# Context of the attention stage divided and split once per tile, over 16 heads, in place of twice over 8

## The chip, the cores and the metric

One NeuronCore of a Trainium2 chip runs the whole program. The metric is the device time of one execution in microseconds (us), as the median of three runs. Engines are named as in the profile: PE (TensorE matmul), PEld (TensorE weight load), DVE (VectorE), ACT (ScalarE), POOL (GpSimd), SP (SyncE).

## What is computed

Two residual blocks over `x` of shape (2, 2048, 512). The first is cross attention with 16 heads of 32 columns over a context of 77 rows; the second, which the change does not touch, is a soft decision tree of depth 8 with 256 leaves.

```python
x = x + _L0_xattn_ref(_layernorm(x), ctx_1024, ctx_1024, W_Q, b_Q, W_K, b_K, W_V, b_V, W_O, b_O)
x = x + _L0_ffn_ref(_layernorm(x), Wq, routers, leaf_keys, leaf_values, Wout_w, Wout_b)

def _L0_xattn_ref(x_q, x_k, x_v, W_Q, b_Q, W_K, b_K, W_V, b_V, W_O, b_O):
    ...
    scores = jnp.einsum('bhld,bhsd->bhls', Q, K) / jnp.sqrt(jnp.float32(dk))
    attn = jax.nn.softmax(scores, axis=-1)
    ctx = jnp.einsum('bhls,bhsd->bhld', attn, V)
    ctx = ctx.transpose(0, 2, 1, 3).reshape(B, L, H * dk)
    return ctx @ W_O + b_O
```

## The kernel before

**Tiles.** The 4096 rows of `x` are 32 tiles of 128 rows, one row per partition. Each tile goes through the attention stage in three consecutive turns of a software pipeline; after all tiles of it, the tree stage runs over pairs of tiles. A matrix product in full precision is made of three fp16 products (`PASSES`: high by high, low by high, high by low), so each operand is split: a high half (an fp16 copy, on ACT or DVE) and a low half (the operand less its high half, on POOL or DVE).

**A turn.** `body(i, ...)` of each engine, for i from -2 to 33, holds the work of that engine in one turn, in four steps g = 0 to 3 (four heads each). The order on each engine is written out by hand there; engines meet by semaphores only (`wait(engine, semaphore, count)`, and `.then_inc`). Turns 2 to 15 and 18 to 29 are hardware loops of two turns per pass (`iterations_a`), the others are unrolled. Turn i computes scores and softmax of tile i, and finishes tile i-1:

- PE, step 0: `scores(i,0)`, `probs_T(i-1,3)` (line 394), `pv(i-1,2)` (line 406), `project(i-2,[2,3])` (line 455), `x_T(i+1)`. Step 1: `scores(i,1)`, `probs_T(i,0)`, `pv(i-1,3)`, `q_chunks(i+1,[0,1])` (line 430). Step 2: `scores(i,2)`, `probs_T(i,1)`, `pv(i,0)`, `q_chunks(i+1,[2])`, `ctx_T(i-1,0)` (line 443), `q_chunks(i+1,[3])`, `ctx_T(i-1,1)`. Step 3: `scores(i,3)`, `probs_T(i,2)`, `pv(i,1)`, `project(i-1,[0,1])`.
- DVE: in each step `row_max` (line 766) and `less_max` (line 774), `probs_low` (line 780); in step 0 also `residual(i-2)` (line 814), in step 1 `stats`, in step 3 `q_bias(i+1)` (line 802), which waits for the last of `q_chunks`.
- ACT: `exp` (line 1028), `probs_high` (line 1034), the copies out of PSUM and the high halves.
- POOL: low halves, and the reciprocal root of the layer norm.

**The path of the context.** The `pv` matmuls leave, for each head, 32 columns of unnormalised context and one column of the sum of its probabilities in PSUM: heads 0 to 7 in bank 4 (`pv` of g = 0 and 1), heads 8 to 15 in bank 5 (g = 2 and 3). From there the context of a tile goes through four engines, in two halves of 256 columns: `inverse_sums` (DVE, line 789: reciprocal of the sums), `context` (DVE, line 795: times that reciprocal, into `cx`), `ctx_high` (ACT, line 1040: high half, into `cxh`), `ctx_low` (POOL, line 1214: low half), `ctx_T` (PE, line 443: four transposes for each half). Half 0 is divided in step 0 of the next turn and half 1 in step 1; the transposes of both follow in step 2, one on either side of the last chunk of the query product. The waits of the two ends, in units of halves:

```python
            def ctx_T(i, half):
                wait(pe, cxl_done, 2 * i + half + 1)
...
                if g % 2 == 0:
                    wait(pe, cx_done, 2 * i + g // 2 - 1)
```

The second stands ahead of `pv` of g = 0 and g = 2: PE may write a bank again once the context of the tile before has been read from it.

Of the kernel before, what the change touches and what calls it, by code (L numbers as in the profile page):

```python
# [22 lines left out]
ALU = mybir.AluOpType  # L23
# [3 lines left out]
P = 128  # L27
# [24 lines left out]
def build(nc, x, ctxT, W_Q, b_Q, W_K, b_K, W_V, b_V, W_O, b_O, Wq, routersT, leafvT, WoutT, Wout_b,  # L52
          eye, eye16, ones_cols, out):
    ctx = ExitStack()
    with ctx:
# [123 lines left out]
        def wait(eng, s, v):  # L179

            if not isinstance(v, int) or v > 0:
                eng.wait_ge(s, v)
# [22 lines left out]
        def o_bank(half):  # L205
            return bank[:, 4 + half, 0:H // 2 * VW]
# [28 lines left out]
        def has(i, *offs):  # L235

            return not isinstance(i, int) or all(0 <= i + o < NT for o in offs)
# [88 lines left out]
        def _(pe):  # L326
# [70 lines left out]
            def pv(i, g, b):  # L397
                n = 4 * i + g
                wait(pe, pTh_done, n + 1)
                wait(pe, pTl_done, n + 1)  # L400
                if g % 2 == 0:
                    wait(pe, cx_done, 2 * i + g // 2 - 1)
                for c in range(RC):
                    at = ((g % 2) * HG + c) * VW
                    for a, w in PASSES:
                        mm = nc.tensor.matmul(  # L406
                            o_bank(g // 2)[:, at:at + 2 * VW], pT[0:CR, n2(g), a, c * P:(c + 1) * P],
                            vd[0:CR, c, b, w, g, :, :], start=(g % 2 == 0 and c == 0 and a == w == 0),
                            stop=(g % 2 == 1 and c == RC - 1 and w == 1), skip_group_check=True)
                mm.then_inc(pv_mm, 1)  # L410
# [22 lines left out]
                    mm.then_inc(q_mm, 1)  # L433

            def ctx_T(i, half):
                wait(pe, cxl_done, 2 * i + half + 1)
                if half == 0:

                    wait(pe, xT_ready, min(i + 3, NT) if isinstance(i, int) else i + 3)
                for a in range(2):  # L440
                    for k in range(half * KC // 2, (half + 1) * KC // 2):
                        at = (a * KC + k) * P
                        mm = nc.tensor.transpose(tr_bank[:, at:at + P], cxh[:, a, k * P:(k + 1) * P], ident16[:])
                if half == 1:
                    mm.then_inc(cxT_mm, 1)
# [14 lines left out]
            def body(i, par, b, b_before):  # L460
# [5 lines left out]
                if isinstance(i, int) and i == NT:  # L466

                    b_x_T(0)
                    project(i - 2, [2, 3])
                    probs_T(i - 1, 3)  # L470
                    pv(i - 1, 2, b_before)
                    b_logits(0, 0, [0])
                    pv(i - 1, 3, b_before)
                    b_logits(0, 0, [1])
                    pe.wait_ge(cx_done, 2 * NT)
                    leaf_values(1, [0, 1])
                    ctx_T(i - 1, 0)
                    ctx_T(i - 1, 1)
                    project(i - 1, [0, 1, 2, 3])
                    b_x_T(1)  # L480
                    leaf_values(1, [2, 3])
                    return
# [146 lines left out]
        def _(dve):  # L629
# [150 lines left out]
                nc.vector.tensor_tensor(pT[0:CR, g % 2, 1, :], pT_bank(g % 2), pT[0:CR, g % 2, 0, :],  # L780
                                        ALU.subtract).then_inc(pTl_done, 1)

            def ctx_of(half):
                return o_bank(half).rearrange("p (h v) -> p h v", v=VW)

            def inverse_sums(i, half):
                n = 2 * i + half
                wait(dve, pv_mm, 2 * n + 2)
                nc.vector.reciprocal(rden[:, half, :], ctx_of(half)[:, :, DK]).then_inc(rden_done, 1)

            def context(i, half):
                n = 2 * i + half
                wait(dve, rden_done, n + 1)
                wait(dve, cxl_done, n - 1)
                nc.vector.tensor_tensor(cx[:, half * (D // 2):(half + 1) * (D // 2)].rearrange("p (h v) -> p h v", v=DK),
                                        ctx_of(half)[:, :, 0:DK], rden[:, half, :].unsqueeze(2).to_broadcast([P, H // 2, DK]),
                                        ALU.mult).then_inc(cx_done, 1)

            def q_bias(i):
                wait(dve, q_mm, i + 1)  # L800
# [16 lines left out]
            def body(i, par, b, b_before):  # L817
# [3 lines left out]
                for g in range(NG):  # L821
# [28 lines left out]
                        q_high(i + 1, 1 - par, 1)  # L850
                    if isinstance(i, int) and i == -1 and g == 3:
                        values_low(1)
                    if g < 2 and has(i, -1):
                        inverse_sums(i - 1, g)
                    if has(i, 0):
                        less_max(i, g)
                    if g == 2 and has(i, 2):
                        aggregate(i + 2)
                    if g == 0 and has(i, -1):
                        probs_low(i - 1, 3)  # L860
                        context(i - 1, 0)
                    if g == 3 and has(i, 2) and not (isinstance(i, int) and i == -1):
                        normalise(i + 2)
                    if g == 3 and isinstance(i, int) and i == NT - 2:
# [3 lines left out]
                    if g == 0 and has(i, -2) and not (isinstance(i, int) and i > NT):  # L868
                        residual(i - 2)
                    if g == 1 and has(i, -1):  # L870
                        context(i - 1, 1)
                    if g == 1 and has(i, 2):
                        stats(i + 2)
                    if isinstance(i, int) and (i, g) == (1, 1):
# [109 lines left out]
        def _(act):  # L984
# [48 lines left out]
                wait(act, pv_mm, n - 1)  # L1033
                nc.scalar.activation(pT[0:CR, g % 2, 0, :], pT_bank(g % 2), ACT.Copy).then_inc(pTh_done, 1)  # L1034

            def ctx_high(i, half):
                cols = slice(half * (D // 2), (half + 1) * (D // 2))
                wait(act, cx_done, 2 * i + half + 1)
                wait(act, cxT_mm, i)
                nc.scalar.activation(cxh[:, 0, cols], cx[:, cols], ACT.Copy).then_inc(cxh_done, 1)  # L1040

            def ctx_T_out(i):
                wait(act, cxT_mm, i + 1)
# [9 lines left out]
            def body(i, par, b, b_before):  # L1053
                for g in range(NG):
                    if isinstance(i, int) and i == -1 and g == 2:
                        keys(0)
                        high_half(V_, vh[:, 0, 0, :], vf[:, 0, :], rows=S).then_inc(hi_set[V_], 1)
                        x_high(i + 2)
                        high_half(V_, vh[:, 1, 0, :], vf[:, 1, :], rows=S).then_inc(hi_set[V_], 1)
                    if isinstance(i, int) and i == 0 and g == 2:  # L1060
                        act.wait_ge(g_mm, 1)
                        nc.scalar.activation(gf, bank[:, 4:6, :].rearrange("p a (m n) -> p (a m) n", m=2)[:, :, 0:NI],
                                             ACT.Copy).then_inc(gf_done, 1)
                    if g == 1 and has(i, 1):
                        x_T_out(i + 1)
                    if g == 2 and has(i, -1):
                        ctx_high(i - 1, 1)
                    if g == 3 and has(i, -1):
                        ctx_T_out(i - 1)
                    if g == 3 and isinstance(i, int) and i == NT - 1:  # L1070
                        act.wait_ge(lv_mm, 1)
                        act.wait_ge(hi_set[G_], KC)
                        nc.scalar.activation(lv_f(0), bank[:, 7, :].rearrange("p (a n) -> p a n", a=2), ACT.Copy).then_inc(lv_copied, 1)
                    if isinstance(i, int) and (i, g) == (NT, 0):
                        b_x_T_out(0)
                    if g == 0 and has(i, -1):
                        probs_high(i - 1, 3)
                    if g > 0 and has(i, 0):
                        probs_high(i, g - 1)
                    if has(i, 0):  # L1080
                        exp(i, g)
                    if g == 0 and has(i, -1):
                        ctx_high(i - 1, 0)
                    if isinstance(i, int) and i == TPB + 1:
                        high_half(G_, g_s[:, 0, g, 0:NI], gf[:, g, :]).then_inc(hi_set[G_], 1)
                    if isinstance(i, int) and (i, g) == (NT - 2, 3):
                        b_x_high(0, 0)
                    if isinstance(i, int) and (i, g) == (NT - 1, 1):
                        b_x_high(0, 1)
                    if isinstance(i, int) and (i, g) == (NT, 2):  # L1090
                        for t in range(2):
                            b_x_normalise(1, t)
                            b_x_high(1, t)
                    if g == 3 and has(i, 2) and not (isinstance(i, int) and i == -1):
                        x_high(i + 2)
                    if isinstance(i, int) and (i, g) == (0, 0):
                        keys(1)
                    if isinstance(i, int) and (i, g) in ((0, 3), (1, 0), (1, 1), (1, 2)):
                        output_weights(NG * i + g - 3)
# [64 lines left out]
        def _(pool):  # L1164
# [43 lines left out]
                wait(pool, xn_done, i + 1)  # L1208
                nc.gpsimd.tensor_tensor(tile_of_x(i), tile_of_x(i), bo_r[:], ALU.add).then_inc(xb_done, 1)

            def ctx_low(i, half):
                cols = slice(half * (D // 2), (half + 1) * (D // 2))
                wait(pool, cxh_done, 2 * i + half + 1)
                nc.gpsimd.tensor_tensor(cxh[:, 1, cols], cx[:, cols], cxh[:, 0, cols], ALU.subtract).then_inc(cxl_done, 1)  # L1214

            def body(i, par, b, b_before):
                if has(i, -1):
                    ctx_low(i - 1, 0)
                if has(i, -1):
                    ctx_low(i - 1, 1)  # L1220
                if isinstance(i, int) and i == 1:
                    output_weights_low([2])
                if has(i, 2):
# [88 lines left out]
```

## Time and profile before

| | us |
|---|---|
| median of 3 runs | 566.27 (566.12 to 568.61) |
| the profiled execution: its time | 567.18 |
| the profiled execution: its span, first to last instruction | 565.2 |
| busy in the span: PE / PEld / DVE / ACT / POOL | 496.4 / 372.8 / 479.0 / 337.6 / 300.5 |
| mean granted TensorE clock, as a share of full speed | 0.958 |

The first 50 us or so load and split the weights. The attention turns follow, until about 403 us, and then the tree stage. A busy time is that of an engine's instructions, so an engine can be the limit with gaps in it, and an engine that is nearly always busy can still be ahead of the one that others wait for: which wait ends last is told by the chain of waits and the timeline.

### The profile page before, as it was taken

To read this page: it belongs to the slowest core of one execution; us is meant where nothing else is said; L and a number is where in the kernel's file an instruction comes from. 1 tells how busy PE (TensorE), PEld (TensorE's weight loads), DVE (VectorE), ACT (ScalarE), POOL (GpSimd) and SP (SyncE) were. 2 spreads that over 40 slices of the span, in tenths; PEclk is the share of its full clock that TensorE was granted. 3 is DMA by queue.
4 is the path that set the end of the run, shared out by engine and by line. 5 is a ranking of instruction groups with operands and counts; after the bars stand their busy time and mean duration, and the time that the engine had idled before them with its cause. 6 is when DMAs were issued, how large, how long until landed. Compare 5 with 4: busy or idle time off the path is not lost.

```text
span 565.2 us, 15849 instructions
## 1 busy us (share of the span) xinstructions
PE 496.4 (88%) x5426; PEld 372.8 (66%) x5426; DVE 479.0 (85%) x1033; ACT 337.6 (60%) x610; POOL 300.5 (53%) x405
## 2 busy tenths in 40 slices
PE   4669699999999999999999999999968778667796
PEld 4257577877877887777787788786645455544562
DVE  2476798989989889999998998999488999999985
ACT  1235566656656666666665666666666766566662
POOL 5214566455455555555545555555676757566550
PEclk9789699999999999999999999999997898997999
DMA  8904920000000000000000000000000101011013
GB/s 286 347 3 95 415 73 2 0 0 0 0 0 0 0 0 0 2 2 2 0 0 0 0 0 0 0 0 2 2 1 1 75 39 75 37 66 45 37 74 150
DMA packets 16244, 25.90 MB, mean 46 GB/s; under 512 B 6283, under 2 KB 9995, under 8 KB 15320
## 3 DMA queue, kind: packets, MB, share of 16 engines
q1 hardware_dynamic: 15928, 25.53, 12.5%
q8 instruction: 17, 0.28, 0.2%
q14 instruction: 11, 0.09, 0.0%
q10 hardware_dynamic: 288, 0.00, 0.0%
HBM read 16.83 MB, written 8.39 MB: 45 GB/s over the span
## 4 chain that ended last, share of the span: by engine, by line
PE 49%; DVE 30%; issue 11%; ACT 5%; DMA 2%; DVEq 1%; SPq 1%; POOL 1%; ACTq 0%; POOLq 0%
PE bank L430 15%; DVE wv_f L953 11%; PE bank L455 7%; PE bank L394 6%; PE bank L406 5%; PE bank L381 5%; DVE cT L802 4%; DVE df L774 3%; ACT pr L1028 3%; DVE st L919 2%; PE bank L419 2%; DVE wk_f L935 2%; PE bank L604 2%; DMA ident<-in_eye 2%; PE bank L576 2%
## 5 line engine op out<-in xcount | busy, mean ns | idle before, releaser
L1028 ACT ACTIVATE pr<-df,dq 128x308 f32<-128x308 f32 x128 | 70.7, 553 | 74.2 <-DVE df L774 74.1
L430 PE MATMUL bank<-xT,wq_s 128*128 128x128 f16 x1536 | 102.3, 220 | 1.8 <-ACT xT L1022 1.7
L455 PE MATMUL bank<-wo_s,v_room 128*128 128x512 f16 x384 | 93.2, 379 | 1.2 <-ACT v_room L1045 1.1
L430 PEld LDWEIGHTS bank<-xT,wq_s 128*128 128x128 f16 x1536 | 89.3, 98 | 2.4 <-ACT xT L1022 1.3
L953 DVE TENSOR_TENSOR wv_f<-wv_f 128x8 f32<-128x8 f32 (+6 forms) x112 | 81.7, 729 | 3.9
L1214 POOL TENSOR_TENSOR cxh<-cx,cxh 128x256 f16<-128x256 f32 x64 | 43.2, 675 | 65.7 <-ACT cxh L1040 65.6
L381 PE MATMUL bank<-kd,qT 128*128 128x308 f16 x384 | 72.4, 298 | 4.5 <-DVE kd L694 3.9
L1034 ACT ACTIVATE pT<-bank 103x384 f16<-103x384 f32 x128 | 62.8, 491 | 21.6 <-PE bank L394 15.5
L394 PE MATMUL bank<-ident,pr 128*103 128x128 f32 x384 | 65.4, 280 | 10.9 <-ACT pr L1028 10.7
L604 PE MATMUL bank<-lv_s,v_room 128*128 128x512 f16 x192 | 51.3, 424 | 24.9 <-DVE wk_f L935 23.2
L780 DVE TENSOR_TENSOR pT<-bank,pT 103x384 f16<-103x384 f32 x128 | 69.4, 542 | 4.3 <-ACT pT L1034 4.1
L1201 POOL TENSOR_TENSOR qT<-cT,qT 128x256 f16<-128x256 f32 x64 | 43.4, 679 | 47.5 <-DVE qT L809 47.5
L394 PEld LDWEIGHTS bank<-ident,pr 128*103 128x103 f32 x384 | 51.4, 170 | 24.2 <-ACT pr L1028 12.6
L766 DVE TENSOR_REDUCE mx<-bank 128x4 f32<-128x308 f32 x128 | 60.0, 469 | 6.4 <-PE bank L381 6.1
L774 DVE TENSOR_TENSOR df<-bank,mx 128x308 f32<-128x308 f32 x128 | 59.5, 465 | 3.7
L406 PE MATMUL bank<-vd,pT 103*128 103x66 f16 x1152 | 56.4, 194 | 0.0
L406 PEld LDWEIGHTS bank<-vd,pT 103*128 103x128 f16 x1152 | 50.5, 98 | 6.4 <-issue 5.2
L1205 POOL TENSOR_TENSOR xnh<-xn,xnh 128x512 f16<-128x512 f32 x32 | 37.7, 1177 | 31.4 <-ACT xnh L1017 31.4
L455 PEld LDWEIGHTS bank<-wo_s,v_room 128*128 128x128 f16 x384 | 33.1, 97 | 32.2 <-ACT v_room L1045 1.2
L604 PEld LDWEIGHTS bank<-lv_s,v_room 128*128 128x128 f16 x192 | 19.3, 106 | 50.9 <-DVE wk_f L935 19.6
L576 PE MATMUL bank<-g_s,xT 128*128 128x255 f16 x384 | 47.9, 284 | 4.4 <-ACT xT L1116 4.4
L381 PEld LDWEIGHTS bank<-kd,qT 128*128 128x128 f16 x384 | 33.7, 99 | 18.0 <-DVE kd L694 4.0
(106 smaller groups left out, 881.7 us busy)
## 6 DMA issues: line engine op xcount, KB each, us to landing
out_x<-wk_f SPq DMA_DIRECT2D x15, 512.0 KB, 2.6
xs<-in_x SPq DMA_DIRECT2D x7, 1024.0 KB, 10.9
wk_f<-in_W_K SPq DMA_DIRECT2D x4, 256.0 KB, 4.7
wq_f<-in_W_Q SPq DMA_DIRECT2D x1, 1024.0 KB, 7.9
wv_f<-in_W_V SPq DMA_DIRECT2D x1, 1024.0 KB, 9.5
xs<-in_x SPq DMA_DIRECT2D x2, 512.0 KB, 10.4
wo_f<-in_W_O SPq DMA_DIRECT2D x1, 1024.0 KB, 12.4
fq_f<-in_Wq SPq DMA_DIRECT2D x1, 1024.0 KB, 12.1
```

Of the source, the lines that this page charges most:

```text
L381: mm = nc.tensor.matmul(s_bank(n2(g)), qT[:, par, a, g, :], kd[:, b, w, g, :], start=(a == w == 0), stop=(w == 1))
L394: mm = nc.tensor.transpose(pT_bank(n2(g))[:, c * P:(c + 1) * P], pr[:, n2(g), c * CR:(c + 1) * CR], ident[:])
L406: mm = nc.tensor.matmul(o_bank(g // 2)[:, at:at + 2 * VW], pT[0:CR, n2(g), a, c * P:(c + 1) * P], vd[0:CR, c, b, w, g, :, :], start=(g % 2 ...
L430: mm = nc.tensor.matmul(qw_bank[:, m * P:(m + 1) * P], wq_s[:, w, k, m * P:(m + 1) * P], xT[:, 0, at:at + P], start=(n == k == 0), stop=(n ...
L455: mm = nc.tensor.matmul(qw_bank, cxT[:, at:at + P], wo_s[:, w, k, :], start=(k == a == w == 0), stop=(k == KC - 1 and w == 1))
L604: mm = nc.tensor.matmul(bank[:, at_bank + t, :], lT[:, at:at + P], lv_s[:, w, c, :], start=(c == a == w == 0), stop=(c == LC - 1 and w == 1))
L766: nc.vector.tensor_reduce(mx[:, g % 2, :], s_of(g), AX_X, ALU.max).then_inc(max_done, 1)
L774: nc.vector.tensor_tensor(df[:, g % 2, :].rearrange("p (h s) -> p h s", h=HG), s_of(g), mx[:, g % 2, :].unsqueeze(2).to_broadcast([P, HG, ...
L780: nc.vector.tensor_tensor(pT[0:CR, g % 2, 1, :], pT_bank(g % 2), pT[0:CR, g % 2, 0, :], ALU.subtract).then_inc(pTl_done, 1)
L953: nc.vector.tensor_tensor(dst[:, :, 0:2 * n].rearrange("p t (n s) -> p t n s", s=2), src[:, :, 0:n].unsqueeze(3).to_broadcast([P, 2, n, 2] ...
L1028: nc.scalar.activation(pr[:, g % 2, 0:GS], df[:, g % 2, :], ACT.Exp, scale=dq[:, DQ_EXP:DQ_EXP + 1]).then_inc(exp_done, 1)
L1034: nc.scalar.activation(pT[0:CR, g % 2, 0, :], pT_bank(g % 2), ACT.Copy).then_inc(pTh_done, 1)
```

## The change

The division and the split of the context are made once for each tile over all 512 columns. On DVE one reciprocal of 16 sums and one product of 512 columns stand in step 1, where those of half 1 stood, and step 0 has neither. ACT has one `ctx_high` of 512 columns, at the place of the second; POOL one `ctx_low` of 512 columns at the head of its turn. All counts on the way are in tiles. On PE, both calls of `ctx_T` now wait for the low half of the whole tile, and `pv` waits for the context of the tile before at g = 0 only, for both banks.

```diff
             def pv(i, g, b):
...
-                if g % 2 == 0:
-                    wait(pe, cx_done, 2 * i + g // 2 - 1)
+                if g == 0:
+                    wait(pe, cx_done, i)
...
             def ctx_T(i, half):
-                wait(pe, cxl_done, 2 * i + half + 1)
+                wait(pe, cxl_done, i + 1)
...
-                    pe.wait_ge(cx_done, 2 * NT)
+                    pe.wait_ge(cx_done, NT)
...
-            def inverse_sums(i, half):
-                n = 2 * i + half
-                wait(dve, pv_mm, 2 * n + 2)
-                nc.vector.reciprocal(rden[:, half, :], ctx_of(half)[:, :, DK]).then_inc(rden_done, 1)
-
-            def context(i, half):
-                n = 2 * i + half
-                wait(dve, rden_done, n + 1)
-                wait(dve, cxl_done, n - 1)
-                nc.vector.tensor_tensor(cx[:, half * (D // 2):(half + 1) * (D // 2)].rearrange("p (h v) -> p h v", v=DK),
-                                        ctx_of(half)[:, :, 0:DK], rden[:, half, :].unsqueeze(2).to_broadcast([P, H // 2, DK]),
-                                        ALU.mult).then_inc(cx_done, 1)
+            ctx_of = bank[:, 4:6, 0:H // 2 * VW].rearrange("p a (h v) -> p a h v", v=VW)
+
+            def inverse_sums(i):
+                wait(dve, pv_mm, 4 * i + 4)
+                nc.vector.reciprocal(rden[:], ctx_of[:, :, :, DK]).then_inc(rden_done, 1)
+
+            def context(i):
+                wait(dve, rden_done, i + 1)
+                wait(dve, cxl_done, i)
+                nc.vector.tensor_tensor(cx[:].rearrange("p (a h v) -> p a h v", a=2, v=DK), ctx_of[:, :, :, 0:DK],
+                                        rden[:].unsqueeze(3).to_broadcast([P, 2, H // 2, DK]), ALU.mult).then_inc(cx_done, 1)
...
-            def ctx_high(i, half):
-                cols = slice(half * (D // 2), (half + 1) * (D // 2))
-                wait(act, cx_done, 2 * i + half + 1)
+            def ctx_high(i):
+                wait(act, cx_done, i + 1)
                 wait(act, cxT_mm, i)
-                nc.scalar.activation(cxh[:, 0, cols], cx[:, cols], ACT.Copy).then_inc(cxh_done, 1)
+                nc.scalar.activation(cxh[:, 0, :], cx[:], ACT.Copy).then_inc(cxh_done, 1)
...
-            def ctx_low(i, half):
-                cols = slice(half * (D // 2), (half + 1) * (D // 2))
-                wait(pool, cxh_done, 2 * i + half + 1)
-                nc.gpsimd.tensor_tensor(cxh[:, 1, cols], cx[:, cols], cxh[:, 0, cols], ALU.subtract).then_inc(cxl_done, 1)
+            def ctx_low(i):
+                wait(pool, cxh_done, i + 1)
+                nc.gpsimd.tensor_tensor(cxh[:, 1, :], cx[:], cxh[:, 0, :], ALU.subtract).then_inc(cxl_done, 1)
```

On DVE, steps 0 and 1 of a turn read before the change as follows (`mx`, `df`: row maximum and scores less it; `pT`: low half of the transposed probabilities; `rden`: reciprocal of the sums; `cx`: the context; `xs`: the residual).

```order
L766 TENSOR_REDUCE mx<-bank 128x4 [waits s_mm]
L789 RECIPROCAL rden<-bank 128x8 [waits pv_mm]
L774 TENSOR_TENSOR df<-bank,mx 128x308 [waits exp_done,max_done]
L780 TENSOR_TENSOR pT<-bank,pT 103x384 [waits pTh_done]
L795 TENSOR_TENSOR cx<-bank,rden 128x256 [waits cxl_done,rden_done]
L814 SCALAR_TENSOR_TENSOR xs<-bank,dq,xs 128x512 [waits xb_done,wo_mm]
L766 TENSOR_REDUCE mx<-bank 128x4 [waits s_mm]
L789 RECIPROCAL rden<-bank 128x8 [waits pv_mm]
L774 TENSOR_TENSOR df<-bank,mx 128x308 [waits exp_done,max_done]
L780 TENSOR_TENSOR pT<-bank,pT 103x384 [waits pTh_done]
L795 TENSOR_TENSOR cx<-bank,rden 128x256 [waits cxl_done,rden_done]
```

And with the change, from `probs_low` of step 0 on:

```order
L780 TENSOR_TENSOR pT<-bank,pT 103x384 [waits pTh_done]
L810 ISA [waits xb_done,wo_mm]
L810 SCALAR_TENSOR_TENSOR xs<-bank,dq,xs 128x512
L182 REGISTER_ALU
L766 TENSOR_REDUCE mx<-bank 128x4 [waits s_mm]
L787 RECIPROCAL rden<-bank 128x16 [waits pv_mm]
L774 TENSOR_TENSOR df<-bank,mx 128x308 [waits exp_done,max_done]
L780 TENSOR_TENSOR pT<-bank,pT 103x384 [waits pTh_done]
L792 TENSOR_TENSOR cx<-bank,rden 128x512 [waits cxl_done,rden_done]
```

The reciprocal and the product of step 0 are gone, and those of step 1 are twice as wide, at the same place.

On ACT, from the `exp` of step 0 to that of step 2, before (`pr`: exponentials; `cxh`: halves of the context; `xT`: copy of the transposed input; `pT`: high half of the transposed probabilities):

```order
L1028 ACTIVATE pr<-df,dq 128x308 [waits pT_mm]
L182 ISA
L1040 ACTIVATE cxh<-cx 128x256 [waits cxT_mm,cx_done]
L1022 ACTIVATE xT<-bank 128x512 [waits q_mm,xT_mm]
L1034 ACTIVATE pT<-bank 103x384 [waits pv_mm,pT_mm]
L182 REGISTER_ALU
L1028 ACTIVATE pr<-df,dq 128x308 [waits pT_mm,sub_done]
L182 REGISTER_ALU
L1040 ACTIVATE cxh<-cx 128x256 [waits cxT_mm,cx_done]
L1034 ACTIVATE pT<-bank 103x384 [waits pv_mm,pT_mm]
```

And with the change:

```order
L1023 ACTIVATE pr<-df,dq 128x308 [waits pT_mm]
L1017 ACTIVATE xT<-bank 128x512 [waits q_mm,xT_mm]
L1029 ACTIVATE pT<-bank 103x384 [waits pv_mm,pT_mm]
L182 REGISTER_ALU
L1023 ACTIVATE pr<-df,dq 128x308 [waits pT_mm,sub_done]
L1034 ACTIVATE cxh<-cx 128x512 [waits cxT_mm,cx_done]
L1029 ACTIVATE pT<-bank 103x384 [waits pv_mm,pT_mm]
```

The first `ctx_high` is gone, and the second is twice as wide, ahead of the same `probs_high`.

On PE, step 2 with the change, where the order of the matmuls is that of before:

```order
L406 MATMUL bank<-vd,pT 128x66 [waits cx_done,pTl_done,pTh_done]
L406 MATMUL bank<-vd,pT 128x66 x8
L430 MATMUL bank<-xT,wq_s 128x128 x12
L443 MATMUL bank<-ident,cxh 128x128 [waits xT_ready,cxl_done]
L443 MATMUL bank<-ident,cxh 128x128 x3
L430 MATMUL bank<-xT,wq_s 128x128 x12
L443 MATMUL bank<-ident,cxh 128x128 [waits cxl_done]
```

Nothing moved here, but the first wait for `cxl_done` now asks for all 512 columns.

## Rows read from the trace of the kernel before

**Rows 1.** Table by stretches: window, busy (instructions) of each engine, PEclk, DMA share, GB/s.

```profile
260.00:300.00 40.00, 39.12 (x522) 31.71 (x520) 35.75 (x85) 24.95 (x48) 20.88 (x31) 1.00 0.00 0
```

**Rows 2.** Chain of waits, 286.5 to 301.5 us: start, us, what.

```profile
297.05 0.68 PE bank L430 x12
...
299.69 0.48 DVE df L774
...
300.80 0.57 PE bank L394 x3
```

**Rows 3.** Timeline of one turn: start, us, engine, line, operation, [idle before it].

```profile
293.37 0.44 PE L406 MATMUL bank<-vd,pT 103*128 103x66 f16 x9
...
293.85 0.21 DVE L789 RECIPROCAL rden<-bank 128x8 f32<-128x8 f32 x1
...
294.79 0.41 DVE L795 TENSOR_TENSOR cx<-bank,rden 128x256 f32<-128x256 f32 x1
...
295.24 0.42 ACT L1040 ACTIVATE cxh<-cx 128x256 f16<-128x256 f32 x1 [0.24 <-DVE cx L795]
...
295.60 0.42 PEld L406 LDWEIGHTS bank<-vd,pT 103*128 103x128 f16 x9
...
295.73 0.67 POOL L1214 TENSOR_TENSOR cxh<-cx,cxh 128x256 f16<-128x256 f32 x1 [2.06 <-ACT cxh L1040]
...
296.66 0.39 PE L443 MATMUL bank<-ident,cxh 128*128 128x128 f16 x4
...
297.86 0.69 DVE L802 TENSOR_TENSOR cT<-bank,bq_c 128x512 f32<-128x512 f32 x1 [0.54 <-PE bank L430]
```

**Rows 4.** Groups by line, whole span: count, busy us, mean ns, idle before.

```profile
L1214 POOL TENSOR_TENSOR cxh<-cx,cxh 128x256 f16<-128x256 f32 x64 | 43.2, 675 | 65.7 <-ACT cxh L1040 65.6
...
L1205 POOL TENSOR_TENSOR xnh<-xn,xnh 128x512 f16<-128x512 f32 x32 | 37.7, 1177 | 31.4 <-ACT xnh L1017 31.4
...
L1040 ACT ACTIVATE cxh<-cx 128x256 f16<-128x256 f32 x64 | 26.6, 416 | 14.3 <-DVE cx L795 14.3
L795 DVE TENSOR_TENSOR cx<-bank,rden 128x256 f32<-128x256 f32 x64 | 26.5, 415 | 0.0
...
L802 DVE TENSOR_TENSOR cT<-bank,bq_c 128x512 f32<-128x512 f32 x32 | 22.1, 690 | 15.4 <-PE bank L430 15.4
...
L1017 ACT ACTIVATE xnh<-xn 128x512 f16<-128x512 f32 x32 | 20.2, 630 | 6.1 <-DVE xn L758 3.6
...
L789 DVE RECIPROCAL rden<-bank 128x8 f32<-128x8 f32 x64 | 12.8, 200 | 4.4 <-PE bank L406 1.0
```

**Rows 5.** Timeline of DVE, line 802, in turns 2 and 30.

```profile
81.27 0.69 DVE L802 TENSOR_TENSOR cT<-bank,bq_c 128x512 f32<-128x512 f32 x1 [0.54 <-PE bank L430]
...
384.07 0.66 DVE L802 TENSOR_TENSOR cT<-bank,bq_c 128x512 f32<-128x512 f32 x1
```

**Rows 6.** Timeline of turn 1.

```profile
65.42 0.41 DVE L795 TENSOR_TENSOR cx<-bank,rden 128x256 f32<-128x256 f32 x1
...
69.17 0.39 PE L443 MATMUL bank<-ident,cxh 128*128 128x128 f16 x4
```

**Rows 7.** Timeline of turn 31.

```profile
391.59 0.41 DVE L795 TENSOR_TENSOR cx<-bank,rden 128x256 f32<-128x256 f32 x1
...
392.70 0.67 POOL L1214 TENSOR_TENSOR cxh<-cx,cxh 128x256 f16<-128x256 f32 x1 [2.67 <-ACT cxh L1040]
...
393.43 0.40 PE L443 MATMUL bank<-ident,cxh 128*128 128x128 f16 x4 [0.41 <-POOL cxh L1214]
```

**Rows 8.** Timeline of turn 32, the last of the attention stage.

```profile
402.66 0.42 DVE L795 TENSOR_TENSOR cx<-bank,rden 128x256 f32<-128x256 f32 x1
...
403.44 0.80 ACT L1105 ACTIVATE xn<-xs,shift,rstd 128x512 f32<-128x512 f32 x1
...
405.13 0.61 PE L443 MATMUL bank<-ident,cxh 128*128 128x128 f16 x8
```

**Rows 9.** Table by stretches, a piece of the tree stage, columns as in rows 1.

```profile
455.00:460.00 5.00, 3.42 (x28) 1.85 (x26) 4.86 (x10) 4.12 (x7) 3.48 (x6) 1.00 0.26 105
```

More of the change, by code:

```diff
@@ L781, in probs_low @@
                                         ALU.subtract).then_inc(pTl_done, 1)
-            def ctx_of(half):
-                return o_bank(half).rearrange("p (h v) -> p h v", v=VW)
-            def inverse_sums(i, half):
-                n = 2 * i + half
-                wait(dve, pv_mm, 2 * n + 2)
-                nc.vector.reciprocal(rden[:, half, :], ctx_of(half)[:, :, DK]).then_inc(rden_done, 1)
-            def context(i, half):
-                n = 2 * i + half
-                wait(dve, rden_done, n + 1)
-                wait(dve, cxl_done, n - 1)
-                nc.vector.tensor_tensor(cx[:, half * (D // 2):(half + 1) * (D // 2)].rearrange("p (h v) -> p h v", v=DK),
-                                        ctx_of(half)[:, :, 0:DK], rden[:, half, :].unsqueeze(2).to_broadcast([P, H // 2, DK]),
-                                        ALU.mult).then_inc(cx_done, 1)
+            ctx_of = bank[:, 4:6, 0:H // 2 * VW].rearrange("p a (h v) -> p a h v", v=VW)
[7 more added lines that the diff above has]
+                                        rden[:].unsqueeze(3).to_broadcast([P, 2, H // 2, DK]), ALU.mult).then_inc(cx_done, 1)
             def q_bias(i):
@@ L852, in body @@
                         values_low(1)
-                    if g < 2 and has(i, -1):
-                        inverse_sums(i - 1, g)
+                    if g == 1 and has(i, -1):
+                        inverse_sums(i - 1)
                     if has(i, 0):
@@ L860, in body @@
                         probs_low(i - 1, 3)
-                        context(i - 1, 0)
                     if g == 3 and has(i, 2) and not (isinstance(i, int) and i == -1):
@@ L870, in body @@
                     if g == 1 and has(i, -1):
-                        context(i - 1, 1)
+                        context(i - 1)
                     if g == 1 and has(i, 2):
@@ L1066, in body @@
                     if g == 2 and has(i, -1):
-                        ctx_high(i - 1, 1)
+                        ctx_high(i - 1)
                     if g == 3 and has(i, -1):
@@ L1081, in body @@
                         exp(i, g)
-                    if g == 0 and has(i, -1):
-                        ctx_high(i - 1, 0)
                     if isinstance(i, int) and i == TPB + 1:
@@ L1209, in x_bias @@
                 nc.gpsimd.tensor_tensor(tile_of_x(i), tile_of_x(i), bo_r[:], ALU.add).then_inc(xb_done, 1)
-            def ctx_low(i, half):
-                cols = slice(half * (D // 2), (half + 1) * (D // 2))
-                wait(pool, cxh_done, 2 * i + half + 1)
-                nc.gpsimd.tensor_tensor(cxh[:, 1, cols], cx[:, cols], cxh[:, 0, cols], ALU.subtract).then_inc(cxl_done, 1)
+            def ctx_low(i):
+                wait(pool, cxh_done, i + 1)
+                nc.gpsimd.tensor_tensor(cxh[:, 1, :], cx[:], cxh[:, 0, :], ALU.subtract).then_inc(cxl_done, 1)
             def body(i, par, b, b_before):
                 if has(i, -1):
-                    ctx_low(i - 1, 0)
-                if has(i, -1):
-                    ctx_low(i - 1, 1)
+                    ctx_low(i - 1)
                 if isinstance(i, int) and i == 1:
```

## The prediction
> **What bounds the kernel now.** I read the table by stretches first, then the chain of waits, then the timeline of one turn. The table [rows 1] shows that PE works 39.12 us of 40 in the middle of the attention stage, at full granted clock (1.00, which is 2.4 GHz), while DVE works 35.75. Both are nearly full, so shares don't decide it. The turns are even: `q_bias`, line 802, stands once in each, and from turn 2 to turn 30 there are 28 spacings [rows 5], (384.07 - 81.27) / 28 = 10.81 us each.
>
> The chain of waits [rows 2] shows how a turn closes. PE's last chunk of the query product (line 430, 12 matmuls, at 297.05) releases `q_bias` on DVE; DVE goes on to `less_max` of step 3 (line 774, 299.69), ACT to its `exp`, and PE takes that up with `probs_T` (line 394, 300.80). From there PE runs without a break to the next last chunk. So whatever delays the last chunk delays the whole turn by as much. The timeline agrees: DVE sat idle 0.54 us ahead of line 802, waiting for PE [rows 3]. DVE is ahead of PE at that point and not behind it.
>
> The transposes `ctx_T` of half 0 (line 443) stand on PE right ahead of that last chunk. Before the change they need only half 0 of the context, which was divided in step 0, long before.
>
> **What is removed.** For each tile one reciprocal (0.20 us) and, as 256 columns took 0.415 us and 512 will be seen to take 0.69, 2 x 0.415 - 0.69 = 0.14 us of product [rows 4]; together 0.34 us of DVE in a turn, if the wider reciprocal costs no more than the narrow one. I count this as nothing, because DVE ends up waiting for PE ahead of line 802 in any case; what it would be worth if that cover were gone is rival A. ACT saves 2 x 0.416 - 0.63 = 0.20 us and POOL 2 x 0.675 - 1.18 = 0.17 us in a turn; both engines wait for `cx` or `cxh` here [rows 3, 4], so this is nothing either. The wait for `cx_done` at `pv` of g = 2 goes away; it asked for a context that had been read most of a turn before, and never held PE. It can save at most the handling of one wait, which I bound by the shortest handover that I use below, 0.06 us, or 29 x 0.06 = 1.7 us in all, and take as nothing.
>
> **What is moved.** `pv` of g = 0 now waits for the whole context of the tile before. PE loads its first weights at 295.60; the wide product would start where that of half 1 does, at 294.79, and end at 294.79 + 0.69 = 295.48 [rows 3, 4]. That is 0.12 us in time. If it were late, the loss would fall into the longer wait that follows on the same engine, so it adds nothing.
>
> **What is added.** Both calls of `ctx_T` now need the low half of all 512 columns. That comes out of a chain of three instructions which starts no earlier than that of half 1 did. The reciprocal in step 1 starts at 293.85, 0.04 us after the end of `pv(i-1,3)` on PE (293.37 + 0.44 = 293.81), so PE releases it, and a freer DVE does not make it earlier [rows 3]. Each of the three has a row of the same shape in this very stage [rows 4], and each handover a pair of rows:
>
> - product, PSUM to SBUF, 128x512 with a broadcast operand: 0.69 (line 802)
> - to ACT: 295.24 - (294.79 + 0.41) = 0.04 [rows 3]
> - high half, 128x512 fp32 to fp16: 0.63 (line 1017)
> - to POOL: 295.73 - (295.24 + 0.42) = 0.07 [rows 3]
> - low half, 128x512: 1.18 (line 1205)
> - to PE: 393.43 - (392.70 + 0.67) = 0.06 [rows 7]
>
> The sum is 2.67 us from the start of the product to the first transpose. Before, the first transpose came at 296.66, 1.87 us after the start of that product [rows 3]. So PE arrives 0.80 us early and stands still, with the last query chunk, the other transposes and `scores(i,3)` queued behind it; DVE waits for the chunk, and everything on the closing chain comes 0.80 us later. I find nothing later in the turn that could give it back: the chunk is on the chain, and so is all that follows.
>
> The upper end for the unknown lengths is that a wide instruction takes as long as both narrow ones: 0.83 + 0.83 + 1.35 and the same handovers, 3.18 us, a stall of 1.31. The lower end is the value taken less 0.06 for the wait that is gone. I take 0.80, since the rows of the same shape are the nearest.
>
> How many turns: from 2 to 30 there are 29, 29 x 0.80 = 23.2 us. In turn 1 ACT and POOL are busy with weights, and the first transpose comes 69.17 - 65.42 = 3.75 us after the product of half 1 started [rows 6]; 2.67 us fit with a microsecond to spare, so nothing. In turn 31 there is no query chunk; the transposes of half 1 already wait for POOL, and start at 393.43. Now all eight start at 391.59 + 2.67 = 394.26, 0.83 later, and eight take 0.61 against 0.40 for four [rows 7, 8]: 1.0 us. In turn 32 the product would start about 0.1 before 402.66, as half 0 no longer stands ahead of it; the transposes come at 402.56 + 2.67 = 405.2, about where they were (405.13), but ACT's first normalisation for the tree stage (line 1105, at 403.44) now stands behind a high half that ends at 402.56 + 0.69 + 0.04 + 0.63 = 403.92 [rows 4, 8]. I take 0.4 us.
>
> **Sum:** 23.2 + 1.0 + 0.4 = 24.6 us, on the profiled execution's own 567.18 us: 591.8. That execution lies 0.9 us above the median of the runs shown, 566.27, from which it would be 590.9. Forecast: **591 us**, 4.4% slower. About 0.5% (2.8 us) is what a measurement of this kernel can tell from no change.
>
> **Rivals.**
>
> A, faster: DVE sets the pace, and what it saves counts. 31 tiles x 0.34 = 10.5 us, 556 us. For it: DVE is busy 35.75 us of 40 [rows 1]. Against it: the 0.54 us that DVE waits for PE in each turn [rows 3]. It would decide only if the widened chain were ready when PE arrives, within 1.87 us and not 2.67, so that the three instructions took 1.70 us and not 2.50. The Trainium skill ("VectorE: DVE Perf Modes", the section on the TRN2 errata and the fixed extra latency per instruction) speaks for this side: "a single large tile pays it once; many small tiles pay it per-tile", and it advises tiles of 512 elements or more. The rows agree on the fixed part, since 0.69 is less than 2 x 0.415 [rows 4]; by that rule alone the sum would be 556, and by the rows on who waits for whom it is 591. Chance 0.04, a quarter of which ends within 0.5%.
>
> B, the stall partly absorbed: if the 0.54 us that DVE idles ahead of line 802 were slack of the turn, only 0.80 - 0.54 = 0.26 us would be left of the stall, 29 x 0.26 + 1.4 = 8.9 us, 576 us. For it: that idle time is there in each turn. Against it: it is a wait for the very chunk that the stall delays [rows 2, 3], so it grows with the stall. Chance 0.07, of which 0.02 within 0.5%.
>
> C, the wide instructions are as dear as two narrow ones, POOL's above all, which works beside a DVE that is nearly full: 29 x 1.31 + 2.4 = 40.4 us, 607 us (turns 31 and 32 lose 0.5 us more each than above). Against it: line 1205 works in the same stage beside the same DVE at 1.18 us [rows 4]. Chance 0.08.
>
> D, a stall in each turn brings PE's granted clock down to half (1.2 GHz): the 12 matmuls after it would take 0.68 us more [rows 2], at least 29 x 0.68 = 19.7 us on top, over 611 us. Against it: a stretch of the tree stage in which PE works 3.42 us of 5 shows a granted clock of 1.00 [rows 9]; with the stall PE would work some 0.9 of the time. Chance 0.02.
>
> **How the numbers follow.** The forecast has 0.79. The range goes half way to B below, (591 + 576) / 2 = 583, and half way to C above, (591 + 607) / 2 = 599: **583 to 599 us**. Faster: 0.03, from A. Within 0.5%: 0.01 from A and 0.02 from B, 0.03. Slower: the rest, 0.94.
>
> **What would show it.** Right: in turns 2 to 30 PE is idle ahead of line 443 by about 0.8 us each, released by POOL, some 23 us in the table of waits, where 0.4 us stood once before; `q_bias` is spaced 11.6 us; the product takes 0.69 us, ACT's high half 0.63, POOL's low half 1.18; DVE's busy time falls by about 10 us, and its idle time ahead of `q_bias` grows to about 1.3 us; the clock stays 1.00; the tree stage is as long as before. Wrong: spacing of 10.8 us or less and no idle time at line 443 (A), a stall with a shorter closing chain behind it (B), rows of 0.83 or 1.35 us (C), a clock below 1.00 in the turns (D).

## The result

| | before | after |
|---|---|---|
| time, us, median of 4 runs | 567.44 (566.12 to 568.61) | 591.80 (590.03 to 593.39) |
| the profiled execution: time / span, us | 567.18 / 565.2 | 592.38 / 590.4 |
| spacing of the query bias on DVE, turns 2 to 30, us | 10.81 | 11.57 |
| busy in the span, us: PE / DVE / ACT / POOL | 496.4 / 479.0 / 337.6 / 300.5 | 503.0 / 475.6 / 328.8 / 294.1 |

The ratio is 1.0421, with a 95% interval of 1.0392 to 1.0450: the change makes the kernel slower by 4.2%, and DVE, ACT and POOL all work less than before.

The table by stretches, with the columns of [rows 1], in the middle of the attention stage after the change:

```profile
260.00:300.00 40.00, 37.23 (x477) 29.23 (x478) 33.65 (x75) 22.68 (x43) 19.28 (x23) 1.00 0.00 1
```

PE works 37.2 us of 40 in place of 39.1 [rows 1], at the same full clock. DVE has fallen from 35.8 to 33.7, so it has more idle time than before and is not the engine that fills up. The timeline of one turn, to be laid beside [rows 3]:

```profile
297.97 0.44 PE L406 MATMUL bank<-vd,pT 103*128 103x66 f16 x9
...
298.45 0.26 DVE L787 RECIPROCAL rden<-bank 128x16 f32<-128x16 f32 x1
...
299.42 0.68 DVE L792 TENSOR_TENSOR cx<-bank,rden 128x512 f32<-128x512 f32 x1
...
300.13 0.63 ACT L1034 ACTIVATE cxh<-cx 128x512 f16<-128x512 f32 x1 [0.50 <-DVE cx L792]
...
300.83 1.16 POOL L1205 TENSOR_TENSOR cxh<-cx,cxh 128x512 f16<-128x512 f32 x1 [3.09 <-ACT cxh L1034]
...
302.05 0.40 PE L443 MATMUL bank<-ident,cxh 128*128 128x128 f16 x4 [0.63 <-POOL cxh L1205]
...
302.28 0.83 PE L430 MATMUL bank<-xT,wq_s 128*128 128x128 f16 x12
...
303.25 0.69 DVE L798 TENSOR_TENSOR cT<-bank,bq_c 128x512 f32<-128x512 f32 x1 [1.04 <-PE bank L430]
```

Read it as a relay: from the product (line 792) to the first transposes (line 443), each row starts 0.03 to 0.07 us after the one above it ends. The last query chunk (line 430) follows the transposes on PE, and the query bias (line 798) follows the chunk. From the start of the product to the first transpose it is 302.05 - 299.42 = 2.63 us, where PE used to come after 1.87 [rows 3]. PE stands in front of the transposes, DVE in front of the query bias, and both show an idle time released by the next one up the chain. Over the whole span, the groups by line, as in [rows 4]:

```profile
L1205 POOL TENSOR_TENSOR cxh<-cx,cxh 128x512 f16<-128x512 f32 x32 | 37.0, 1158 | 101.7 <-ACT cxh L1034 101.7
...
L443 PE MATMUL bank<-ident,cxh 128*128 128x128 f16 x256 | 24.7, 220 | 19.3 <-POOL cxh L1205 19.3
...
L798 DVE TENSOR_TENSOR cT<-bank,bq_c 128x512 f32<-128x512 f32 x32 | 22.1, 691 | 29.9 <-PE bank L430 29.9
...
L792 DVE TENSOR_TENSOR cx<-bank,rden 128x512 f32<-128x512 f32 x32 | 21.8, 681 | 0.0
...
L1034 ACT ACTIVATE cxh<-cx 128x512 f16<-128x512 f32 x32 | 20.2, 630 | 16.6 <-DVE cx L792 16.5
```

**Where the 25.2 us of the two spans came from.** The starts of the query bias divide the attention stage, and two rows near its end divide the rest. These are its rows in turns 2 and 30 after the change, to be laid beside [rows 5]:

```profile
83.24 0.69 DVE L798 TENSOR_TENSOR cT<-bank,bq_c 128x512 f32<-128x512 f32 x1 [1.05 <-PE bank L430]
...
407.31 0.69 DVE L798 TENSOR_TENSOR cT<-bank,bq_c 128x512 f32<-128x512 f32 x1 [0.36 <-PE bank L430]
```

| stretch | before | after | difference, us |
|---|---|---|---|
| start to the query bias of turn 0 (nothing changed ahead of it) | 52.23 | 53.30 | +1.07 |
| turn 0 to 1 | 18.04 | 17.68 | -0.36 |
| turn 1 to 2 | 11.00 | 12.26 | +1.26 |
| turn 2 to 30, 28 spacings | 302.80 | 324.07 | +21.27 |
| turn 30 to the second leaf product of turn 31 on PE (line 545) | 9.59 | 11.10 | +1.51 |
| from there to the copy of the last transposed context on ACT | 12.52 | 12.93 | +0.41 |
| from there to the end | 159.02 | 159.06 | +0.04 |

The 28 spacings carry 21.27 of it, 0.76 us each in the mean, which is 2.63 - 1.87. The tree stage takes as long as before.

### The profile page after: what moved, and what is told of

Read it like the earlier page. It is cut to its first block, busy times and chain, and to the rows that moved or that the text cites. A ratio compares the mean times of both kernels' runs of the same rounds, so it can differ in the third digit from the quotient of the medians.

```text
span 590.4 us, 15399 instructions
## 1 busy us (share of the span) xinstructions
PE 503.0 (85%) x5426; PEld 375.0 (64%) x5426; DVE 475.6 (81%) x969; ACT 328.8 (56%) x578; POOL 294.1 (50%) x373
## 4 chain that ended last, share of the span: by engine, by line
issue 29%; DVE 27%; PE 18%; POOL 18%; ACT 3%; DMA 2%; SPq 1%; DVEq 1%; POOLq 1%; ACTq 0%
DVE wv_f L948 10%; POOL cxh L1205 6%; POOL xs L1201 5%; PE bank L430 5%; DVE cT L798 4%; DVE qT L805 3%; POOL qT L1193 3%; POOL xnh L1197 3%; DVE st L914 2%; PE bank L443 2%; DVE wk_f L930 2%; PE bank L576 2%; PE bank L604 2%; DMA ident<-in_eye 2%; PE bank L356 1%
## 5 line engine op out<-in xcount | busy, mean ns | idle before, releaser
L1205 POOL TENSOR_TENSOR cxh<-cx,cxh 128x512 f16<-128x512 f32 x32 | 37.0, 1158 | 101.7 <-ACT cxh L1034 101.7
L604 PE MATMUL bank<-lv_s,v_room 128*128 128x512 f16 x192 | 52.5, 431 | 23.8 <-DVE wk_f L930 22.0
L798 DVE TENSOR_TENSOR cT<-bank,bq_c 128x512 f32<-128x512 f32 x32 | 22.1, 691 | 29.9 <-PE bank L430 29.9
```

The costliest lines, as they stand in the source:

```text
L604: mm = nc.tensor.matmul(bank[:, at_bank + t, :], lT[:, at:at + P], lv_s[:, w, c, :], start=(c == a == w == 0), stop=(c == LC - 1 and w == 1))
L1205: nc.gpsimd.tensor_tensor(cxh[:, 1, :], cx[:], cxh[:, 0, :], ALU.subtract).then_inc(cxl_done, 1)
```

## The experiments

The theory is that of the forecast: product, high half and low half of 512 columns form a chain into the transposes, the transposes stand ahead of the last query chunk, and the turn pays for each 0.1 us of that chain. Two rivals remained for the slowing itself: **hand-back of the banks** (the first `pv` of a turn waits for the whole product before it may write) and **DVE late** (the wide product pushes the rest of DVE's turn back). Beside them stood the open question of the other sign: is what DVE saves worth anything?

| run | time, us, median | kernel before, same chip | ratio, 95% interval | spacing of turns 2 to 30, us |
|---|---|---|---|---|
| 1 POOL in halves | 579.65 | 568.22 | 1.0145 (1.0079 to 1.0210) | 11.10 |
| 2 ACT and POOL in halves | 573.01 | 568.22 | 1.0065 (1.0038 to 1.0092) | 10.91 |
| 3 DVE in halves, ACT and POOL whole | 583.80 | 568.22 | 1.0258 (1.0202 to 1.0314) | 11.30 |
| 4 late transposes, changed kernel | 561.92 | 568.22 | 0.9872 (0.9819 to 0.9925) | 10.61 |
| 5 extra DVE work off the path | 593.20 | 569.10 | 1.0420 (1.0383 to 1.0457) | 11.58 |
| 6 extra DVE work on the path | 603.07 | 569.10 | 1.0601 (1.0564 to 1.0638) | 11.90 |
| 7 late transposes, kernel before | 562.43 | 569.10 | 0.9901 (0.9869 to 0.9932) | 10.61 |
| 8 late transposes, changed kernel, again | 563.60 | 569.10 | 0.9897 (0.9863 to 0.9931) | 10.61 |

Runs 1 to 4 share a chip, and so do 5 to 8. The spacing is (start of the query bias in turn 30 - start in turn 2) / 28 of the profiled execution, for run 1 (394.20 - 83.49) / 28.

### 1. POOL's low half in halves again

```diff
             def ctx_low(i):
                 wait(pool, cxh_done, i + 1)
-                nc.gpsimd.tensor_tensor(cxh[:, 1, :], cx[:], cxh[:, 0, :], ALU.subtract).then_inc(cxl_done, 1)
+                for half in range(2):
+                    cols = slice(half * (D // 2), (half + 1) * (D // 2))
+                    nc.gpsimd.tensor_tensor(cxh[:, 1, cols], cx[:, cols], cxh[:, 0, cols], ALU.subtract).then_inc(cxl_done, 1)
...
-                wait(pe, cxl_done, i + 1)
+                wait(pe, cxl_done, 2 * i + half + 1)
```

> The changed kernel with POOL's low half again in two halves of 256 columns (DVE's product and ACT's high half stay whole), and the transposes of half 0 waiting for the first of them only. Theory (a chain of three wide instructions stands ahead of the first transpose, and each 0.1 us of it costs 0.1 us in each of 29 turns): the chain falls from 2.63 us (0.68 + 0.03 + 0.63 + 0.07 + 1.16 + 0.06) to 2.15 (0.68 in place of 1.16), against 1.87 us after which PE arrives; the stall at line 443 falls from 0.76 to 0.28 us, the spacing of the query bias from 11.58 to 11.10 us, the time from 592 by 29 x 0.48 = 14 to 578 us. Rival, hand-back of the banks (the first pv of a turn now waits for the whole product): POOL has no part in it, 592 us. Rival, DVE late (the wide product pushes row maximum, exp and the rest of DVE's turn back): 592 us as well.

Measured: 579.65 us, spacing 11.10. The groups by line of this run show PE's idle time at the transposes, 19.3 us after the change, down to 5.2:

```profile
L443 PE MATMUL bank<-ident,cxh 128*128 128x128 f16 x256 | 24.9, 220 | 5.2 <-POOL cxh L1207 1.5
```

The wait is not gone: the spacing is still 0.29 us over the 10.81 of before, and PE's idle time shows less of a stall than it costs (see the signs below). Half the length of one instruction on POOL, an engine that is about half idle, takes the ratio from 1.0421 to 1.0145, some 12 us. Neither rival has a part for POOL.

### 2. ACT and POOL in halves, only DVE whole

```diff
             def ctx_high(i):
...
-                nc.scalar.activation(cxh[:, 0, :], cx[:], ACT.Copy).then_inc(cxh_done, 1)
+                for half in range(2):
+                    cols = slice(half * (D // 2), (half + 1) * (D // 2))
+                    nc.scalar.activation(cxh[:, 0, cols], cx[:, cols], ACT.Copy).then_inc(cxh_done, 1)
```

with `ctx_low` in halves that wait for each half of it, and the transposes waiting as in run 1.

> The changed kernel with ACT's high half and POOL's low half in two halves of 256 columns each; only DVE's reciprocal and product are whole. Theory: the chain ahead of the first transpose is 0.68 + 0.03 + 0.42 + 0.07 + 0.68 + 0.06 = 1.94 us, 0.07 over the 1.87 at which PE arrives, so the stall nearly goes: spacing 10.88 us, time 592 - 29 x 0.69 = 572 us, of which about 2 are the last turns. Rivals hand-back of the banks and DVE late: the wide product is still there at the same place, 592 us.

Measured: 573.01 us, spacing 10.91 against 10.81 before the change at all. With the wide product still in place, most of the loss is gone. So the wide product on DVE is nearly harmless by itself, and hand-back of the banks and DVE late, for which it is the cause, can own 0.1 us of a turn at most.

### 3. The reverse: DVE in halves, ACT and POOL whole

The kernel before, with these parts of the change alone (and the product's wait for `cxl_done` counted in tiles):

```diff
-            def ctx_high(i, half):
+            def ctx_high(i):
...
-                wait(act, cx_done, 2 * i + half + 1)
+                wait(act, cx_done, 2 * i + 2)
...
-            def ctx_low(i, half):
+            def ctx_low(i):
...
-                wait(pe, cxl_done, 2 * i + half + 1)
+                wait(pe, cxl_done, i + 1)
```

> The kernel before with ACT's high half and POOL's low half whole, and DVE's reciprocal and product in their two halves and places of before (the first pv of a turn waits for half 0 alone). Theory: the chain from the second product is 0.41 + 0.03 + 0.63 + 0.07 + 1.16 + 0.06 = 2.36 us, so PE waits 0.49 us at line 443, spacing about 11.3 us, 567.4 + 29 x 0.49 + 2 = 584 us. Rivals hand-back of the banks and DVE late: nothing of either is left, 567 us.

Measured: 583.80 us, spacing 11.30, that is 0.49 over the kernel before, as the lengths of the chain give it. Both rivals said 567.

### 4. Both transposes behind the last query chunk

```diff
                             q_chunks(i + 1, [2])
-                        if has(i, -1):
-                            ctx_T(i - 1, 0)
-                        if has(i, 1):
                             q_chunks(i + 1, [3])
                         if has(i, -1):
+                            ctx_T(i - 1, 0)
                             ctx_T(i - 1, 1)
```

> The changed kernel with both transposes of the context behind the last query chunk on PE, in place of on either side of it. Theory: PE reaches the transposes 0.68 us later and finds them 0.08 to 0.1 us short of ready; that wait, and the 0.22 us of the first four transposes, no longer stand ahead of the query bias. The closing chain of a turn loses the stall of 0.76 and the 0.22: spacing 11.58 - 0.98 = 10.6 us, time 592 - 29 x 0.98 = 563.5 us, under the 567 of the kernel before. If PE's own work sets the pace first, spacing stays near the 10.8 of before: 569 us. Rivals hand-back of the banks and DVE late: order of the transposes has no part in it, 592 us, or 592 - 29 x 0.22 = 585 us.

Measured: 561.92 us, spacing 10.61. The table by stretches of this run shows the limit it then meets:

```profile
260.00:300.00 40.00, 39.91 (x511) 31.34 (x509) 36.11 (x81) 24.67 (x46) 21.63 (x28) 1.00 0.00 0
```

PE works 39.91 us of 40. The chain of three wide instructions is as long as before (POOL's row is 1.16 us); only what stands behind it has changed, and the loss is gone.

### 5 and 6. The same extra instruction on DVE, in two places

```diff
+            def extra(i):
+                if isinstance(i, int) and i == 1:
+                    dve.wait_ge(bo_in, 16)
+                nc.vector.tensor_reduce(mx1[:, 7:8], bo_r[:, 0:D // 2], AX_X, ALU.max)
...
                         probs_low(i - 1, 3)
+                        extra(i)
```

Run 5 has it there, in step 0; run 6 has it in step 1, on the line ahead of `context(i - 1)`.

> The changed kernel with one more reduction of 128x256 on DVE in step 0 of each turn (from 1 on), where the product of half 0 stood; its result is used by nothing. About 0.4 us. Theory: DVE idles 0.58 us there in each turn, waiting for the projection on PE, and the chain into the transposes is released by PE behind it; nothing changes, spacing 11.58 us, 592 us. Rival, DVE sets the pace (and what the change saves there counts): 32 x 0.41 = 13 us more, 605 us.

> The changed kernel with the same extra reduction in step 1 of each turn, right ahead of the wide product. Theory: it lengthens the chain into the transposes by its 0.4 us (somewhat less where it overlaps its neighbours), which the closing chain pays in each of 29 turns and the last two pay once each: spacing about 11.97 us, 592 + 31 x 0.4 = 604 us. Rival, some slack in the turn takes up part of a stall: clearly less than 0.3 us a turn, under 601 us.

Measured: 593.20 us and spacing 11.58 with the extra work off the path, 603.07 us and 11.90 with the same work on it. The timeline of DVE in run 5, where the extra reduction takes from the idle time ahead of the residual and leaves 0.25 us of 0.58:

```profile
295.42 0.41 DVE L798 TENSOR_REDUCE mx<-bo_r 128x1 f32<-128x256 f32 x1
296.08 0.75 DVE L815 SCALAR_TENSOR_TENSOR xs<-bank,dq,xs 128x512 f32 x1 [0.25 <-PE bank L455]
```

and in run 6, where the product starts 294.32 - 293.99 = 0.33 us after it, as neighbours on DVE overlap by some 0.08 us:

```profile
293.99 0.41 DVE L798 TENSOR_REDUCE mx<-bo_r 128x1 f32<-128x256 f32 x1
294.32 0.68 DVE L792 TENSOR_TENSOR cx<-bank,rden 128x512 f32<-128x512 f32 x1
```

The spacing grew by 11.90 - 11.57 = 0.33: the turn passes on the whole of it, and none is absorbed. Thirteen us of DVE work in step 0 are free, so the little that the change takes away there was free as well: before the change, too, DVE waited for PE ahead of the residual, 0.35 us in the turn of [rows 3].

### 7 and 8. Late transposes without and with the wide context

Run 7 makes the edit of run 4 in the kernel before; run 8 is the kernel of run 4 again, on the same chip.

> The kernel before with both transposes of the context behind the last query chunk on PE; the context stays in halves. Theory: half 1 is ready long before PE comes there (the chain of 256 columns takes 1.8 us, PE comes at 2.55), so there is no stall, and the 0.22 us of the first four transposes leave the closing chain; PE then runs without a break as in the late order of the changed kernel, about 10.55 to 10.6 us a turn: 567.5 - 29 x 0.23 = 561 us, or 560 with the shorter end of the stage. If the gain of the late order needed the wide context, 567 us.

> The late order on the changed kernel again, beside the one above on the same chip. Theory: PE sets the pace in both, so the turns are equal (10.55 us) but for a wait of at most 0.1 us; the wide context costs only the last two turns, 1.5 to 2 us: 562 us, 0.3% over the one above. If DVE's saving counts once the stall is gone: under the one above.

Measured: 562.43 and 563.60 us, ratios 0.9901 and 0.9897 with intervals that nearly coincide, spacing 10.61 in both. The two can't be told apart. PE is as full in run 7:

```profile
260.00:300.00 40.00, 39.66 (x507) 31.06 (x506) 36.51 (x87) 25.53 (x50) 22.32 (x31) 1.00 0.00 0
```

Both beat the kernel before by 1%. The late order is the gain; the wide context adds nothing to it, and takes nothing from it that shows.

## Why the prediction was right, and where it was not

- **What closes a turn**: right. The last query chunk releases DVE, and what delays the chunk delays the turn. Run 6 is the direct proof (0.33 in, 0.33 out), and run 4 the counter-proof (the same chain behind the chunk costs nothing).
- **The length of the chain**, the term that carries the sum: 2.67 us forecast, 2.63 measured. Product 0.68 for 0.69, high half 0.63 for 0.63, low half 1.16 for 1.18; the handovers 0.03, 0.07 and 0.06. Rows of the same shape in the same stage were good prices. The 1.18 was the mean of line 1205 before the change, which a few longer rows (up to 1.60) raise; its median was 1.16.
- **The stall**: 0.80 a turn forecast, 0.76 measured in 28 spacings. Runs 1 to 3 change the time from the product's start to the first transpose to 293.24 - 291.09 = 2.15, 299.42 - 297.49 = 1.93 and 294.73 - 292.36 = 2.37 us (one turn of each timeline). Added to 10.81, what they have over 1.87 gives spacings of 11.09, 10.87 and 11.31; the runs have 11.10, 10.91 and 11.30. Rival B (part of the stall absorbed) is out with run 6, rival C (wide instructions as dear as two narrow ones) with the rows above, rival D (the clock) with the 1.00 of the stretch.
- **What is moved**: right. The weights of the first `pv` were forecast to load 0.12 us after the wide product ends. After the change they load at 300.21, and the product ends at 299.42 + 0.68 = 300.10, so hand-back of the banks holds nothing in this turn.
- **Turn by turn**: turn 1 was forecast at nothing, turn 2 at 0.80, and they came to -0.36 and +1.26. Turn 31 was forecast at 1.0 and cost 1.51. Turns 2 and 31 were mis-sized in the same way, and not in the chain. From the product to the query bias turn 2 grew nearly as forecast, by 0.78, from 81.27 - 78.20 = 3.07 to 83.24 - 79.39 = 3.85 us. In turn 31 the transposes start 417.95 - 415.32 = 2.63 us after the product in place of 1.84 [rows 7], and eight take 0.62 us in place of 0.40 for four, which is 1.01 more together. What the forecast left out, 0.48 and 0.49 us, lies ahead of the product. There a 256-column copy of the query to fp16 on DVE got longer. That of turn 30, after the change (408.63) and before it (385.36):

```profile
408.61 0.67 POOL L1193 TENSOR_TENSOR qT<-cT,qT 128x256 f16<-128x256 f32 x1
408.63 0.79 DVE L805 CAST qT<-cT 128x256 f16<-128x256 f32 x1
```

```profile
385.36 0.28 DVE L809 CAST qT<-cT 128x256 f16<-128x256 f32 x1
```

  It took 0.5 us longer beside POOL's instruction. In turn 1 the first of the two copies took 0.96 us in place of 0.29 beside an instruction of POOL of 128x512, and the second 0.58 in place of 0.86. That POOL's work fell differently in these unrolled turns, and that this is what the 0.48 and 0.49 us are, is read from the trace; no run here tests it. Turn 32: 0.4 forecast, 0.41 measured.
- **The start** gave 1.07 us that nothing in the change explains. It is no cost of the change: in run 5, which is the changed kernel up to that point, the same stretch takes 52.24 us. Without it the sum of 24.6 us would stand against 24.1.
- **What DVE saves**: forecast as 0.34 us in a turn and counted as nothing. Nothing is right (run 5), but the 0.34 was wrong: DVE's busy time fell by 479.0 - 475.6 = 3.4 us, 0.11 in each of 32 turns, and not by "about 10". The sums of the groups do fall by 9, but neighbours on DVE overlap in the records, and busy time counts an overlap once. Before the change, in step 0 of the turn of [rows 3], the reciprocal starts at 290.70, while `row_max` ends at 290.31 + 0.46 = 290.77. In the 0.98 us from the start of `row_max` to that of `probs_low`, DVE is busy for 0.97 us with the reciprocal and for 0.86 without it. In one turn that is 0.11, and 0.33 for the product of step 0 (0.41 less an overlap of 0.08), less 0.27 and 0.05 for the wider product and reciprocal: 0.12 us. The reciprocal also lay in a gap, so the order gains next to no time by its going: `less_max` starts 0.58 us after `row_max` starts, where it took 0.59. And the wide reciprocal is not as cheap as the narrow one (0.26 against 0.20), so the product starts 299.42 - 298.45 = 0.97 us after it, not 0.94.
- **Rival A** rested on that 0.34. The Trainium skill ("VectorE: DVE Perf Modes", the section on the TRN2 errata) has it, of instructions that read SBUF, that a large tile pays the fixed part once; the rows show the same for the product, which reads PSUM: 0.68 against 2 x 0.415. But run 5 shows that even 0.41 us of DVE work in a turn is worth nothing there, and run 2 that narrow instructions on ACT and POOL win 19 us back. In this kernel the rule holds for the work of one engine, and is outweighed where three engines work in relay.
- **The signs named**: spacing 11.6 (11.57) and the lengths came; PE's idle time at line 443 is 19.3 us on PE and not 23. The profile's matmul ends are modelled and run into the wait: before the change the chunk ahead of the transposes (line 430, 295.99 + 0.83) ends at 296.82 by its row, 0.16 us after the transposes start. So PE's idle time of a stall (0.63) is less than what the stall costs (0.76); the spacing tells the cost. DVE's idle time ahead of the query bias grew to 1.05 us and not 1.3, because the wide product also pushes `stats` and `row_max` of step 2 back by 0.26 us into it.

## What to carry to other kernels

An instruction cut in halves in a chain through several engines is a pipeline: the first half's transposes wait for half of each link. Joining the halves saves each engine its fixed part and makes the consumer wait for the sum of the whole links; price both, and look first at what stands behind the consumer on its engine. Here the better edit was of another kind: work that the closing chain does not need (the transposes) moved from ahead of the instruction that closes the turn to behind it, which won 1% with either form of the context.

## What the runs showed of the hardware

- A reciprocal on DVE costs more for each element than a product: 8 further columns took 0.26 - 0.20 = 0.06 us, some 7.5 ns each, where the product took (0.681 - 0.415) / 256, about 1 ns. The Trainium skill ("VectorE: DVE Perf Modes", the walkthrough of the 8-slice pipeline) says that a reciprocal runs on divide operations of two slices "with a repeat count of 8". The ratio here, about 7, is near that; no run varies the width of the reciprocal alone.
- DVE's copy of 128x256 from fp32 to fp16 takes 0.29 us alone, and 0.59 us when POOL is in the middle of a low half of the same size. After the change:

```profile
303.97 0.29 DVE L805 CAST qT<-cT 128x256 f16<-128x256 f32 x1
...
304.34 0.67 POOL L1193 TENSOR_TENSOR qT<-cT,qT 128x256 f16<-128x256 f32 x1 [1.58 <-DVE qT L805]
...
304.57 0.59 DVE L805 CAST qT<-cT 128x256 f16<-128x256 f32 x1
```

  The second copy ends 0.15 us after POOL's instruction does (305.16 and 305.01), as if it had waited for it. So do all copies of the query in the two traces that start within one of POOL's 128x256 or 128x512 low halves: they end 0.14 to 0.16 us after it. The Trainium skill ("SBUF — State Buffer", the section on SBUF's two sides) says that VectorE in a two-port mode and GpSimd take a shared pair of ports by turns, whole instructions at a time; these rows agree, and no run here varies it. A row of the kernel before does not fit it as it stands, by the rough spans that the profile has for POOL: POOL's power of 128x2 (line 1259) runs from 384.51 for 0.71 us, and a copy that starts within it, at 384.76, takes 0.29 us, as alone.
